# Decoder layer: near score chunks moved to the end of a tile's scores, one bank traded between scores and values, side jobs split into column tiles inside tiled runs

**Profile.** How to read it: one execution, slowest core, us unless ns; L and a number is a source line. 1 busy time by engine, 2 the same in 40 slices (tenths; PEclk the granted TensorE clock), 3 DMA queues, 4 the chain that set the end, 5 groups by cost and what they waited for, 6 DMA issues and landing times.

```text
span 523.6 us, 10843 instructions
## 1 busy us (share of the span) xinstructions
PE 435.6 (83%) x4280; PEld 233.6 (45%) x4280; DVE 358.0 (68%) x748; ACT 258.0 (49%) x460; POOL 113.0 (22%) x115
## 2 busy tenths in 40 slices
PE   5456599898999999999999999858999999963451
PEld 3311374356563466643566537746332433412131
DVE  2859678778678877788778762245366657649794
ACT  2300147764358654477544585303586775731342
POOL 3324033023032130130310400004205335311001
PEclk9667699999899999999999999957799999985565
DMA  5697800000000000000000000000000000000001
GB/s 126 174 195 184 220 15 1 2 2 1 3 2 1 2 3 1 3 1 1 1 3 3 1 1 1 3 1 0 9 1 1 15 8 8 15 0 1 0 1 40
DMA packets 10985, 13.74 MB, mean 26 GB/s; under 512 B 4892, under 2 KB 8573, under 8 KB 10365
## 3 DMA queue, kind: packets, MB, share of 16 engines
q1 hardware_dynamic: 10941, 13.11, 10.5%
HBM read 10.91 MB, written 2.20 MB: 25 GB/s over the span
## 4 chain that ended last, share of the span: by engine, by line
PE 73%; DVE 14%; issue 5%; ACT 3%; POOL 2%; DMA 1%; POOLq 0%; SPq 0%; DVEq 0%; ACTq 0%
PE ps L1691 12%; PE ps L1541 12%; PE ps L1654 11%; PE ps L1662 9%; PE ps L1778 7%; PE ps L1788 6%; PE ps L1659 3%; DVE half_max L1153 2%; PE ps L1547 2%; PE ps L1553 1%; DVE x_den_rec L1428 1%; ACT probs L930 1%; PE ps L1747 1%; POOL q_rows L772 1%; PE ps L1508 1%
## 5 line engine op out<-in xcount | busy, mean ns | idle before, releaser
L930 ACT ACTIVATE probs<-ps 128x512 f32<-128x512 f32 x256 | 139.8, 599 | 102.8 <-PE ps L1654 53.9
L1179 DVE TENSOR_REDUCE half_max<-ps 128x1 f32<-128x512 f32 x224 | 141.7, 685 | 33.0 <-PE ps L1541 32.4
L1541 PE MATMUL ps<-k_rows,q_rows 120*128 120x512 bf16 x256 | 85.0, 406 | 3.1 <-DVE half_max L1153 2.8
L828 POOL TENSOR_TENSOR q_blk<-q_wide,dmask 128x512 f32<-128x512 f32 x32 | 40.8, 1276 | 195.1 <-ACT q_wide L912 179.0
L1662 PE MATMUL ps<-q_rows,k_rows 120*128 120x192 bf16 (+7 forms) x376 | 74.7, 279 | 4.3 <-ACT probs L930 1.8
L1691 PE MATMUL ps<-probs,v_ext 128*32 128x192 f32 (+3 forms) x960 | 69.7, 400 | 0.7 <-ACT probs L930 0.7
L1654 PE MATMUL ps<-q_blk,pe_win 128*64 128x64 f32 x1472 | 61.5, 228 | 0.0
L1654 PEld LDWEIGHTS ps<-q_blk,pe_win 128*64 128x64 f32 x1472 | 54.4, 141 | 10.0 <-issue 6.0
L1374 DVE TENSOR_TENSOR p_sum<-p_sum,xp 128x2048 f32<-128x2048 f32 x19 | 44.1, 2321 | 16.0 <-ACT xp L978 16.0
L1662 PEld LDWEIGHTS ps<-q_rows,k_rows 120*128 120x128 bf16 x376 | 31.7, 100 | 40.9 <-ACT probs L930 20.6
L1160 DVE TENSOR_REDUCE bias_max<-ps 128x2 f32<-128x258 f32 x64 | 26.8, 422 | 21.0 <-PE ps L1547 20.6
(11 more groups left out here) (194 smaller groups left out, 511.7 us busy)
## 6 DMA issues: line engine op xcount, KB each, us to landing
k_rows<-k_parts_d SPq DMA_DIRECT2D x12, 216.2 KB
q_rows<-q_parts_d SPq DMA_DIRECT2D x4, 576.0 KB
k_rows<-in_onehot_dram SPq DMA_DIRECT2D x4, 432.4 KB
k_parts_d<-k_part SPq DMA_DIRECT2D x3, 288.2 KB, 3.0
cx<-in_ctx_dram SPq DMA_DIRECT2D x18, 48.0 KB, 1.8
q_parts_d<-q_part SPq DMA_DIRECT2D x3, 256.0 KB, 3.0
w_ffn<-in_w_ffn_dram SPq DMA_DIRECT2D x1, 768.0 KB, 5.9
xT<-in_xT_dram SPq DMA_DIRECT2D x1, 512.0 KB
```

Source lines behind the costliest of these rows:

```text
L828: pool.tensor_tensor(dst, src, mask, ALU.mult).then_inc(wide_used, 1)
L930: act.activation(probs[:, T % NBUF, c * 512:(c + 1) * 512], ps[:, SCORE_BANKS[n % len(SCORE_BANKS)], :], ACT.Exp).then_inc(scores_used, 1)
L1179: dve.tensor_reduce(half_max[:, u, c:c + 1], src, AX.X, ALU.max).then_inc(side_used, 1)
L1541: return pe.matmul(out, qr(hg, u // NT, u % NT * P, P), kr(hg, u // NT, c * 512, 512), start=True, stop=True)
```

**Timings so far.**

| what | before |
|---|---|
| median of 3 runs | 524.63 us (524.22 to 525.82) |
| profiled execution, its own time | 525.46 us |
| span of that execution's profile | 523.6 us |
| mean granted TensorE clock | 0.883 |
| TensorE matmuls busy (PE) | 435.6 us, 83% |
| weight loads busy (PEld) | 233.6 us, 45% |
| VectorE busy (DVE) | 358.0 us, 68% |
| ScalarE busy (ACT) | 258.0 us, 49% |
| GpSimd busy (POOL) | 113.0 us, 22% |
| the chain that ended last | TensorE 73%, VectorE 14%, issue 5%, ScalarE 3% |

**Task.**

```python
qh = qh / math.sqrt(d)
scores = jnp.einsum('bhid,bhjd->bhij', qh, kh)
rel = jnp.clip(pos[None, :] - pos[:, None], -K, K) + K      # K = 64
bias_r = jnp.einsum('bhid,rd->bhir', qh, rel_pe)
bias = jnp.take_along_axis(bias_r, jnp.broadcast_to(rel[None, None], (b, h, l, l)), axis=-1)
attn = jax.nn.softmax(scores + bias, axis=-1)
out = jnp.einsum('bhij,bhjd->bhid', attn, vh)
```

**Patch.** Within a tile the far chunks now come first and the near ones last, so that a near tile's bias matmuls stand directly before the values of the tile before. Bank 3 goes from the side jobs to the scores (four banks in turn), bank 5 from the values to the side jobs, and the values of all stages use bank 4, so that a stage's first values wait for the copy of the stage before. Side jobs that the timetable puts into a tiled run, the row constants excepted, are issued as two matmuls of 64 output rows each in place of one of 128. The timetable's constants and its rule for tiled runs change with it.

```diff
--- before.py
+++ after.py
@@ -138,8 +138,8 @@
 CHUNK = 512
 NCH = G * CHUNK // 512
 NBUF = 4
-SCORE_BANKS = (0, 1, 2)
-SIDE = (6, 7, 3)
+SCORE_BANKS = (0, 1, 2, 3)
+SIDE = (6, 7, 5)
 FAR_STEPS = 3
 R_STEPS = 8
@@ -208,10 +208,18 @@
 def slot_plan(J, c):
+
     plan = score_plan(J, c)
     biased = sorted({p[0] for p in plan if p[2] == "bias"})
-    slots = [[p for p in plan if p[0] in biased]] if biased else []
-    return slots + [[p for p in plan if p[0] == n] for n in range(NCH) if n not in biased]
+    slots = [[p for p in plan if p[0] == n] for n in range(NCH) if n not in biased]
+    if biased:
+        slots.insert(len(SCORE_BANKS) - len(biased), [p for p in plan if p[0] in biased])
+    return slots
+
+
+def chunk_order(T):
+
+    return list(dict.fromkeys(p[0] for slot in slot_plan(T % NT, T // NT % 2) for p in slot if p[2] != "bias"))
 def tile_order(T):
@@ -228,23 +236,25 @@
 def main_plan():
+
     out = []
     for T in range(TILES + 1):
         for what, tile, x in tile_order(T):
             J, c = tile % NT, tile // NT % 2
             if what == "slot":
+                order = chunk_order(tile)
                 for p in slot_plan(J, c)[x]:
                     n = p[5] * (B16 if p[2] == "near" else 1)
-                    out.append((p[2] == "bias", tile, p[0], NS_BIAS if p[2] == "bias" else max(NS_LEAST, n * NS_COLUMN)))
+                    out.append((p[2] == "bias", tile, order.index(p[0]), NS_BIAS if p[2] == "bias" else max(NS_LEAST, n * NS_COLUMN)))
             else:
                 out.append((True, tile, -1, G * value_plan(J, c)[x][2] * NS_COLUMN))
     return out
 NS_COLUMN = 0.4167
-NS_BIAS = 32.0
+NS_BIAS = 67.0
 NS_LEAST = 56.0
-NS_TURN = 130.0
+NS_TURN = 92.0
 NS_THROUGH = 225.0
 NS_SIGNAL = 50.0
 NS_EXP = 600.0
@@ -252,7 +262,7 @@
 NS_CONST = 2800.0
 NS_COPY = 690.0
 NS_ROWS = 1050.0
-RUN_IDLE = 600.0
+NS_SPLIT = 20.0
 JOB_NS = {"max": (213.0, 617.0, 690.0), "bias": (112.0, 430.0, 480.0), "query": (213.0, 617.0, 690.0), "rows": (300.0, 690.0, 720.0)}
@@ -270,14 +280,16 @@
             first_of.setdefault(m[1], i)
     needs = {first_of[s * NT]: job_place("rows", s) for s in range(1, STAGES)}
     needs[0] = LEAD
-    chunks, ready_chunks = 0, []
+    chunks, ready_chunks, in_tiles = 0, [], []
     pe = scalar = vector = 0.0
     tiled = False
-    exp_end, free = {}, [0.0] * len(side)
+    exp_end, free, copied = {}, [0.0] * len(side), {}
     k, turns, values_in, nat_from, rows_at = 0, [], {}, 0, 0.0
     def main_ready(m):
-        return exp_end.get(m[1] * NCH + m[2] - len(SCORE_BANKS), 0.0) if m[2] >= 0 else exp_end[m[1] * NCH + NCH - 1]
+        if m[2] >= 0:
+            return exp_end.get(m[1] * NCH + m[2] - len(SCORE_BANKS), 0.0)
+        return max(exp_end[m[1] * NCH + NCH - 1], copied.get(m[1] / NT - 1, 0.0))
     def allowed(job, i):
         return job[0] != "query" or i >= first_of[max(0, job[1] - 1) * NT]
@@ -300,15 +312,12 @@
                 if not forced:
                     if start > pe and wait < 150.0:
                         break
-                    if tiled and m[0]:
-                        run = max(pe, main_ready(m))
-                        for later in main[i:]:
-                            if not later[0]:
-                                break
-                            run += later[3]
-                        if start > pe or run + NS_TURN + ns + NS_THROUGH - vector < RUN_IDLE:
-                            break
-                if tiled:
+                    if tiled and m[0] and start > pe:
+                        break
+                in_tiles.append(tiled and m[0] and job[0] != "rows")
+                if in_tiles[-1]:
+                    pe += NS_SPLIT
+                elif tiled:
                     pe += NS_TURN
                     tiled = False
                 if job[0] == "rows" and job[2] == 0:
@@ -348,7 +357,8 @@
         if m[2] < 0 and last_of[m[1], -1] == i and m[1] % NT == NT - 1:
             values_in[m[1] // NT] = min(k, len(side))
             vector = max(vector, pe + NS_THROUGH) + NS_COPY
-    return turns, values_in, ready_chunks
+            copied[m[1] // NT] = vector + NS_SIGNAL
+    return turns, values_in, ready_chunks, in_tiles
 def build(nc, t):
@@ -675,7 +685,7 @@
         JOBS = side_plan()
         EMPTIED = emptied()
-        TURNS, VALUES_IN, READY_CHUNKS = timetable()
+        TURNS, VALUES_IN, READY_CHUNKS, IN_TILES = timetable()
         @block.sync
         def _(sp):
@@ -921,10 +931,10 @@
                 for T in range(s * NT, (s + 1) * NT):
-                    for c in range(NCH):
-                        n = T * NCH + c
+                    for x, c in enumerate(chunk_order(T)):
+                        n = T * NCH + x
                         side_copies(n)
-                        if c == 0:
+                        if x == 0:
                             act.wait_ge(probs_used, T + 1)
                         act.wait_ge(scores_ready, n + 1)
                         act.activation(probs[:, T % NBUF, c * 512:(c + 1) * 512],
@@ -1221,7 +1231,7 @@
                 hg, c = s // 2, s % 2
                 dve.wait_ge(probs_used, (s + 1) * NT + NBUF)
-                dve.tensor_copy(o_grp[:, hg, c * CHUNK:(c + 1) * CHUNK], ps[:, OB + c, :]).then_inc(o_copied, 1)
+                dve.tensor_copy(o_grp[:, hg, c * CHUNK:(c + 1) * CHUNK], ps[:, OB, :]).then_inc(o_copied, 1)
             first_jobs()
             dve.wait_ge(first_used, FIRST_JOBS)
@@ -1536,21 +1546,27 @@
             def kr(hg, g, a, n):
                 return k_rows[:, (hg * G + g) * KW + a:(hg * G + g) * KW + a + n]
-            def max_job(out, hg, u, c):
-
-                return pe.matmul(out, qr(hg, u // NT, u % NT * P, P), kr(hg, u // NT, c * 512, 512), start=True, stop=True)
-
-            def bias_job(out, hg, u):
+            def max_job(out, hg, u, c, n=P):
+
+                for a in range(0, P, n):
+                    mm = pe.matmul(out[a:a + n, :], qr(hg, u // NT, u % NT * P + a, n), kr(hg, u // NT, c * 512, 512),
+                                   start=True, stop=True)
+                return mm
+
+            def bias_job(out, hg, u, n=P):
                 for w in range(2):
                     g, i = (u + w) // NT, (u + w) % NT
-                    mm = pe.matmul(out[:, w * NREL:(w + 1) * NREL], qr(hg, g, i * P, P), kr(hg, g, S, NREL),
-                                   start=(w == 0), stop=True, skip_group_check=True)
+                    for a in range(0, P, n):
+                        mm = pe.matmul(out[a:a + n, w * NREL:(w + 1) * NREL], qr(hg, g, i * P + a, n), kr(hg, g, S, NREL),
+                                       start=(w == 0), stop=True, skip_group_check=True)
                 return mm
-            def query_job(out, hg, g, c):
-
-                return pe.matmul(out, sel_q[:, :], qr(hg, g, c * 512, 512), start=True, stop=True)
+            def query_job(out, hg, g, c, n=P):
+
+                for a in range(0, P, n):
+                    mm = pe.matmul(out[a:a + n, :], sel_q[:, a:a + n], qr(hg, g, c * 512, 512), start=True, stop=True)
+                return mm
             def rows_job(out, c, w):
@@ -1589,12 +1605,13 @@
                         taken, count = EMPTIED[k - len(SIDE)]
                         other = wide_ready if JOBS[k - len(SIDE)][0] == "query" else side_taken
                         pe.wait_ge(other if taken else side_used, count)
+                    n = HALF if IN_TILES[k] else P
                     if kind == "max":
-                        mm = max_job(side_bank(k), hg, u, c)
+                        mm = max_job(side_bank(k), hg, u, c, n)
                     elif kind == "bias":
-                        mm = bias_job(side_bank(k), hg, u)
+                        mm = bias_job(side_bank(k), hg, u, n)
                     elif kind == "query":
-                        mm = query_job(side_bank(k), hg, u, s % 2)
+                        mm = query_job(side_bank(k), hg, u, s % 2, n)
                     else:
                         mm = rows_job(side_bank(k), s % 2, u)
                     mm.then_inc(side_ready, 1)
@@ -1630,10 +1647,10 @@
                 stage, J = T // NT, T % NT
                 hg = stage // 2
-                ops = slot_plan(J, stage % 2)[s]
+                ops, order = slot_plan(J, stage % 2)[s], chunk_order(T)
                 seen = set()
                 for at, (chunk, col, kind, g, i, n) in enumerate(ops):
-                    number = T * NCH + chunk
+                    number = T * NCH + order.index(chunk)
                     dst = ps[:, SCORE_BANKS[number % len(SCORE_BANKS)], :]
                     first = chunk not in seen
                     seen.add(chunk)
@@ -1675,13 +1692,13 @@
                     if J == 0:
                         pe.wait_ge(v_ext_ready, hg + 1)
-                        if stage >= 2:
-                            pe.wait_ge(o_copied, stage - 1)
+                        if stage > 0:
```

(3 more changed lines are left out.)

**Effect.** New time over old: 0.9737, so faster.

| what | before | after |
|---|---|---|
| median of 4 runs | 525.23 us (524.22 to 526.85) | 512.51 us (511.6 to 513.2) |
| profiled execution: its time, its span | 525.46, 523.6 us | 513.2, 511.3 us |
| stages, from the end of the first row copy to the end of the last value matmul | 279.1 us | 261.7 us |
| from there to the start of the output projection | 7.4 us | 10.7 us |
| turns between tiled and full width in the order of TensorE's work (counted) | 241 | 135 |

The ratio is 0.9737, with a 95% interval of 0.9718 to 0.9756: 12.7 us faster. The stages became 17.4 us shorter, and 3.3 us of that went again right behind them; they also began 1.3 us later, for which no run shows a cause.

What follows compares the result with a forecast made beforehand. TensorE was taken to bound the self-attention stages. Savings of 8 us (turns) and 5 us (fourth score bank), less 4 us for split side jobs and value copies, made 9 us: 515.5 us, range 506 to 524 us.

Steps and rivals of the forecast that it cites:

- TensorE's pace: Self-attention stages: TensorE, busy 29.82 of 30 us, sets the time until VectorE, with some 5.6 us of room, takes over.
- The turns: Near tiles of the stages: one entry and return instead of two, about 0.2 us each, 40 tiles, 8 us saved.
- The fourth bank: Far tiles of the stages: removes part of the steps through an exponential of 0.61 us, up to 6 us, counted 5.
- The split jobs: Some hundred side jobs issued in halves: an added 0.02 to 0.04 us each, 2 to 4 us in all.
- the strongest way to a slower time: Split side jobs' halves run one after the other: 18 us more, time near 530 us; chance of slower 0.10.
- The seven copies of the one value bank: Seven stage boundaries: values wait for a copy of 0.70 us, mostly hidden behind a tile's scores, 1 us added.

**Why the prediction was right, and where its terms were not.**

The forecast of a faster kernel, 515.5 us within 506 to 524 us, held: 512.5 us. The main cause is that TensorE lost two brakes at once in the self-attention stages. The fourth score bank took the exponentials off its path, and side jobs split into column tiles could stand between the bias matmuls without a turn from tiled to full width and back. The side jobs were also done in time, so that VectorE's constants no longer held up the next stage. Over the stages TensorE stood idle for 0.5 us in place of 9.9 us and was busy for 261.2 us in place of 269.2 us. Neither the bank nor the split jobs are enough: with the banks alone the kernel took 524.1 us against 525.8 us before, and with the order and the split jobs but three banks 523.8 us against 526.0 us; with both, 512.5 us with the new order and 512.8 us with the old one.

- **What bounds it.** TensorE's pace was said to set the stages' time, with room on VectorE. That held but for the stages' starts: the stages went from 279.1 to 261.7 us, and VectorE was busy for 76% of them in place of 72%. But the pace was read from one stretch with 29.82 us of TensorE work in 30, which showed neither the idle time of 9.9 us nor the turns (241). Part of the idle time was VectorE's path: four of the seven later stages started with a wait of 1.2 us for rows made from its constants.
- **The turns, put at 8 us and at the order of the chunks: about the right number, but only in company, and the total did not gain.** The sum had 80 turns fewer at 0.10 us, read from what the first job behind a tiled run pays; that the way in costs as much was assumed. In one tile with the same work in both kernels, whole jobs in place of split ones cost 1.00 us for eight turns, 0.125 us each. The Trainium skill, "TensorEngine Tiling (Array Packing)", Key Properties, says that a change of tiling mode drains TensorE; that a turn has a price here agrees with it. Of the 106 turns that went (241 to 135), 78 are the order's: with the near chunks first again and all else kept there are 213, and the stages take 5.4 us more. But the order saves them only where the side jobs are split. Alone on the old kernel it left 253 turns and took 529.0 us, 3.1 us more than before, since whole side jobs broke up the longer runs. And with all else in place the total was the same without it (512.8 us), as the end of the stages gave 4.1 us back.
- **The fourth bank, put at 5 us: mis-sized, and not a term of its own.** Taken from the changed kernel it cost 11.3 us; the exponentials and the query copies between them then had 13 + 3 us of the chain through the stages. Given to the old kernel it saved 1.6 us, with an interval that reaches no change: the waits for exponentials went, but a wait of 1.2 to 1.3 us for rows made from VectorE's constants then stood at the start of every later stage, 9.9 us in all.
- **The split jobs, put as a cost of 2 to 4 us: the wrong sign.** No row of the trace stood behind the 0.02 to 0.04 us a job, and there were 126 jobs in place of some hundred. Between bias matmuls of 64 rows the halves cost nothing beyond the 0.11 and 0.22 us that the jobs stream in whole; between value matmuls of 32 rows a split maximum job held the values up for 0.33 us and a whole one for 0.32 us. Issued whole in the same places, the 126 jobs made the kernel 20 us slower, 532.6 us: 108 interruptions, 216 turns. So the strongest way to a slower time, halves that run one after the other, did not come about.
- **The seven copies of the one value bank, put at 1 us: not seen inside the stages, where no wait for a copy is left in the list.** What the sum left out was the eighth copy, at the end. The last values now end 0.6 us ahead of the last small matmuls of the normalization, so VectorE normalizes first and copies 2 us later. TensorE pauses for 2.8 us, and the next 16 matmuls run at a granted clock of 0.50 and take 3.60 us (2.73 us in the kernel before, behind a pause of 0.9 us). With that copy moved ahead of the normalization they took 1.95 us, and the same kernel 506.4 us.

So the sum came out near the truth by luck, because its errors went opposite ways: a bank worth more in company and a cost that was a saving against an order that paid nothing in the end. What stays open: the timetable's new constants and its looser rule were not tried apart from the split jobs, nor were four score banks and the new order tried with whole jobs placed by the old rule. The order alone, too, had no wait at the stages' starts, so that part of the gain need not be the split jobs'.

**What to carry to other kernels.**

When two resources each stop the same engine just short of its pace, taking one away shows little (here 1.6 us), since the other comes to stand in its place; judge such parts by taking each out of the finished kernel as well as by adding it alone. Filler work for another engine that sits between tiled matmuls should be cut to the tile width of that run: halves of 64 rows were free between bias matmuls of 64 rows and gained nothing between values of 32 (quarters of 32 rows were not tried). When a stage gets shorter, look at who arrives first behind it: an engine whose program puts the less urgent work first can give the gain back.

**What was not expected of the hardware.**

- Two matmuls of 64 output rows, 512 columns each, between bias matmuls of 64 rows took no longer together than one of 128 rows (0.22 us, from a run of 2.21 us that is the sum of 1.55 us of bias and 0.66 us of four jobs); between value matmuls of 32 rows they took 0.33 us, and one whole matmul in the same place 0.32 us.
- Behind a pause of 2.8 us on TensorE at the end of the stages the granted clock was 0.50, and 16 matmuls took 3.60 us; with the side jobs whole, behind the same pause, it was 0.60 and they took 3.04 us. Behind a pause of 0.9 us they took 1.95 us with the near chunks first, 2.36 us with the banks alone, 2.73 us in the kernel before and 2.96 us with three score banks. So a longer pause went with a slower clock, but did not settle it alone. The Trainium skill, "TensorE: Matmul & The Clock Gate", Part 1, tells of two levels, 1.2 and 2.4 GHz; the 0.50 and 1.00 here agree with it.
